# A decoder layer's last stage: one loop over 19 sorted tiles split into a loop of 19 and a loop of 16

**Profile.** How to read it: one execution, slowest core, us unless ns; L and a number is a source line. 1 busy time by engine, 2 the same in 40 slices (tenths; PEclk the granted TensorE clock), 3 DMA queues, 4 the chain that set the end, 5 groups by cost and what they waited for, 6 DMA issues and landing times.

```text
span 808.1 us, 14421 instructions
## 1 busy us (share of the span) xinstructions
PE 726.1 (90%) x4404; PEld 557.4 (69%) x4405; DVE 507.7 (63%) x1349; ACT 301.2 (37%) x599; POOL 221.8 (27%) x280
## 2 busy tenths in 40 slices
PE   4769989999999999999988746999999999999994
PEld 3646656677666776656654534888888888888883
DVE  3777886666866677566776542466566666656663
ACT  3514455525545246443466411222222222222220
POOL 0504333326333362343422240011111111111111
PEclk9959999999999999999999986999999999999999
DMA  8568453304543044420457110101010110110100
GB/s 244 154 183 222 118 132 79 80 0 132 152 108 78 0 131 128 133 57 21 131 134 254 56 66 13 27 24 38 15 37 26 39 39 26 39 39 26 38 27 3
DMA packets 41332, 65.69 MB, mean 81 GB/s; under 512 B 11207, under 2 KB 13255, under 8 KB 41296
## 3 DMA queue, kind: packets, MB, share of 16 engines
q1 hardware_dynamic: 36768, 56.85, 26.4%
q0 software_dynamic: 2800, 8.43, 2.8%
q10 hardware_dynamic: 1728, 0.01, 0.1%
HBM read 26.43 MB, written 14.46 MB: 51 GB/s over the span
## 4 chain that ended last, share of the span: by engine, by line
PE 74%; DVE 9%; issue 6%; POOL 4%; ACT 3%; DMA 3%; SPq 0%; POOLq 0%; DVEq 0%; ACTq 0%
PE A L459 12%; PE A L460 11%; PE A L461 11%; PE B L678 4%; PE num L564 4%; PE B L529 4%; PE C L551 4%; PE den L564 3%; PE num L459 2%; PE num L461 2%; PE num L460 2%; POOL rope L932 2%; PE C L461 2%; PE C L459 2%; PE C L460 2%
## 5 line engine op out<-in xcount | busy, mean ns | idle before, releaser
L459 PE MATMUL A<-arena 128*128 128x512 f32 (+2 forms) x472 | 179.6, 380 | 7.8 <-DVE arena L1301 2.9
L460 PE MATMUL A<-arena 128*128 128x512 f32 (+2 forms) x472 | 173.8, 368 | 0.0
L461 PE MATMUL A<-arena 128*128 128x512 f32 (+2 forms) x472 | 173.6, 368 | 0.0
L1077 DVE CUSTOM_DVE_ANT_0 B<-B,cst 128x128 f32<-128x128 f32 (+3 forms) x256 | 122.8, 509 | 79.4 <-PE B L529 74.8
L459 PEld LDWEIGHTS A<-arena 128*128 128x128 f32 x472 | 91.7, 194 | 28.3 <-issue 7.5
L1301 DVE TENSOR_TENSOR arena<-B,arena 128x512 fp32r<-128x512 f32 x77 | 53.0, 688 | 80.0 <-ACT arena L882 80.0
L796 ACT ACTIVATE probsA<-C 128x512 f32<-128x512 f32 (+1 forms) x128 | 62.6, 494 | 105.0 <-PE C L551 104.4
L461 PEld LDWEIGHTS A<-arena 128*128 128x128 f32 x472 | 90.9, 193 | 14.8
L460 PEld LDWEIGHTS A<-arena 128*128 128x128 f32 x472 | 91.6, 194 | 12.3
L551 PE MATMUL C<-arena 128*128 128x256 f32 (+2 forms) x256 | 91.0, 364 | 5.9 <-ACT probsB L796 3.0
L529 PE MATMUL B<-arena 96*128 96x256 f32 (+2 forms) x256 | 82.0, 365 | 14.9 <-DVE mx L1077 9.7
(11 more groups left out here) (154 smaller groups left out, 1321.7 us busy)
## 6 DMA issues: line engine op xcount, KB each, us to landing
arena<-rope SPq DMA_DIRECT2D x192, 128.0 KB, 2.5
probsB<-sorted_rows SPq DMA_DIRECT2D x20, 256.5 KB, 2.6
sorted_rows<-ybuf SPq DMA_DIRECT2D x20, 256.0 KB, 4.0
x_in<-in_x_dram SPq DMA_DIRECT2D x4, 1024.0 KB, 6.6
rows<-in_x_dram SPq DMA_DIRECT2D x4, 1024.0 KB, 7.4
x_in<-in_ctx_dram SPq DMA_DIRECT2D x2, 1024.0 KB, 8.0
rope<-in_ctx_dram SPq DMA_DIRECT2D x2, 1024.0 KB, 8.3
probsA<-in_L_attn_w_qkv_dram SPq DMA_DIRECT2D x2, 768.0 KB, 8.1
```

Of the source, the lines that this page charges most:

```text
L459: pe.matmul(o, l_hi, r_hi, start=first, stop=False)
L460: pe.matmul(o, l_hi, r_lo, start=False, stop=False)
L461: return pe.matmul(o, l_lo, r_hi, start=False, stop=last)
L1077: a = dve.tensor_tensor_reduce(scores, scores, mask[:, S - w:S], 1.0, -3.0e38, ALU.add, ALU.max, mx[:, qt, h:h + 1])
```

**Starting point.**

| | before |
|---|---|
| median of 3 runs | 808.37 us (805.52 to 808.49) |
| the profiled execution's own time | 810.1 us |
| its span | 808.1 us |
| mean granted TensorE clock | 0.962 |
| TensorE busy | 726.1 us (90%) |
| VectorE busy | 507.7 us (63%) |
| ScalarE busy | 301.2 us (37%) |
| GpSimd busy | 221.8 us (27%) |
| 480 to 500 us: TensorE busy, granted clock | 11.47 of 20 us, 0.59 |
| 600 to 700 us: TensorE, VectorE, ScalarE, GpSimd busy | 100.0, 61.9, 26.9, 16.8 us |
| 600 to 700 us: granted clock | 1.00 |

**Task.**

```python
x = layernorm(x + attention(x))                  # 16 heads, causal, rotary

# cross: ctx_2048 serves as Wg, Wu and Wd of four experts; the expert is chosen by token id
eid = minimum(clip(ids, 0, 24999) // 6250, 3)
g = silu(einsum('bsd,fd->bsf', x, W[e]));  u = einsum('bsd,fd->bsf', x, W[e])
y = einsum('bsf,df->bsd', g * u, W[e])           # kept where eid == e
x = layernorm(x + y)

# ffn
rw = softmax(top_2(x @ W_gate.T))
shared = relu(x @ W_up.T) @ W_down.T
x = layernorm(x + shared + sum(rw) * (x @ W_expert))
```

**Modification.** The loop over 19 tiles becomes two. The first (x_slot) does only the cross sublayer for the 19 padded tiles. Its rows of x2 go, by an indirect DMA of GpSimd, to a new DRAM tensor x2_rows at their compact places (sorted, but without padding; the place is computed in the sort and carried as one more column of each row). The second (f_slot) loads them back as 16 full tiles and does the ffn sublayer. x1 is loaded into three buffers in turn, of which ScalarE no longer copies one; x2 into two. Buffers of x2_out and places turn by three, token ids by two. Both gating products stay on VectorE, reading z from PSUM, with sq for the one between. The two norms have buffers of their own. The padding column is written by two DMAs instead of one.

```diff
--- before.py
+++ after.py
+    x2_rows = nc.dram_tensor("x2_rows", [NTOK, D + 1], F32).ap()
+    x2_v = x2_rows.rearrange("(t p) r -> t p r", p=P)
+    sorted_3 = sorted_rows[0:SORTED // 3 * 3 * P, :].rearrange("(t q p) r -> t q p r", p=P, q=3)
+    x2_2 = x2_rows.rearrange("(t q p) r -> t q p r", p=P, q=2)
...
+        x1_ring = [rows[:, k, 0:D + 2] for k in range(3)]
+        obuf = rows[:, 3, 0:D]
+        vv_flat = vv[:].rearrange("p a t d -> p (a t d)")
+        x2_out = [vv_flat[:, k * (D + 1):(k + 1) * (D + 1)] for k in range(3)]
         probsB_flat = probsB[:].rearrange("p h s -> p (h s)")
-        x1_in = probsB_flat[:, 0:ROW]
-        x1_res = probsB_flat[:, ROW:2 * ROW]
+        x2_ring = [probsB_flat[:, k * (D + 1):(k + 1) * (D + 1)] for k in range(2)]
...
+        def number(t, ring):
+            return ring * t[0] + t[1]
+
+        def place_in(t, ring):
+            return t[1] % ring
+
+        def turn(t, ring):
+            return t[0] + t[1] // ring
+
+        def later(value):
+            return not isinstance(value, int) or value > 0
...
+            def load_x1(t):
+
+                i, k = number(t, 3), place_in(t, 3)
+                if later(i - 2):
+                    hold(sp, sp_passed, x1_free, i - 2)
+                src = sorted_v[i, :, 0:D + 2] if isinstance(i, int) else sorted_3[bass.ds(t[0], 1), t[1], :, 0:D + 2].rearrange("o p r -> (o p) r")
+                sp.dma_start(x1_ring[k], src).then_inc(x1_loaded[k], 16)
+
+            def load_x2(t):
+
+                j, k = number(t, 2), place_in(t, 2)
+                if later(j - 1):
+                    hold(sp, sp_passed, e_read, j - 1)
+                hold(sp, sp_passed, x2_scattered, 16 * (j + E))
+                src = x2_v[j, :, :] if isinstance(j, int) else x2_2[bass.ds(t[0], 1), t[1], :, :].rearrange("o p r -> (o p) r")
+                sp.dma_start(x2_ring[k], src).then_inc(x2_loaded[k], 16)
+
+            for i in range(3):
+                load_x1((0, i))
+            with sp.Fori(1, SORTED // 3) as r:
+                for m in range(3):
+                    load_x1((r, m))
+            load_x1((0, SORTED - 1))
+            for j in range(2):
+                load_x2((0, j))
+            with sp.Fori(1, NTILE // 2) as r:
+                for m in range(2):
+                    load_x2((r, m))
+            sp.wait_ge(out_stored, 16 * NTILE)
 
 
...
+            def x1_transposes(t):
+                i, k = number(t, 3), place_in(t, 3)
+                pe.wait_ge(x1_loaded[k], 16 * turn(t, 3) + 16)
+                if later(i):
+                    pe.wait_ge(xt_read, i)
+                for k4 in range(KT):
+                    mm = pe.transpose(ringB[0][:, k4 * P:(k4 + 1) * P], x1_ring[k][:, k4 * P:(k4 + 1) * P], ident)
+                mm.then_inc(xt_done, 1)
+
+            def gu_transposes(t):
+                i = number(t, 3)
+                pe.wait_ge(gu_done, i + 1)
+                if later(i):
+                    pe.wait_ge(gt_read, i)
+                for k in range(KT):
+                    mm = pe.transpose(ringB[1][:, k * P:(k + 1) * P], gu[:, k * P:(k + 1) * P], ident)
+                mm.then_inc(gt_done, 1)
+
+            def z_part(t):
+                i = number(t, 3)
+                e = expert_of(t)
+                pe.wait_ge(xt_read, i + 1)
+                if later(i):
                     pe.wait_ge(gu_done, i)
                 times(z_bank[:], x1T_hi, x1T_lo, selected(e)).then_inc(z_done, 1)
 
-            def y_part(i, e, n):
-                pe.wait_ge(t_read, n + 1)
-                if not isinstance(i, int):
+            def y_part(t):
+                i = number(t, 3)
+                e = expert_of(t)
+                pe.wait_ge(gt_read, i + 1)
+                if later(i):
                     pe.wait_ge(y_read, i)
                 times(y_bank[:], guT_hi, guT_lo, selected(e)).then_inc(y_done, 1)
 
...
+            def u_part(t):
+                j = number(t, 2)
+                pe.wait_ge(xt_read, SORTED + j + 1)
+                if later(j):
+                    pe.wait_ge(relu_done, j)
                 times(u_bank[:], x2T_hi, x2T_lo, lambda k: (up_hi[:, k, :], up_lo[:, k, :])).then_inc(u_done, 1)
 
-            def e_part(i, half):
-                if half == 0:
-                    pe.wait_ge(e_read, i)
+            def e_part(t, half):
+                j = number(t, 2)
+                if half == 0 and later(j):
+                    pe.wait_ge(e_read, j)
                 times(ringC[half][:, 0:EH], x2T_hi, x2T_lo,
                       lambda k: (we_hi[:, k, half, :], we_lo[:, k, half, :])).then_inc(e_done, 1)
 
-            def d_part(i, n):
-                pe.wait_ge(t_read, n + 1)
-                pe.wait_ge(d_read, i)
+            def d_part(t):
+                j = number(t, 2)
+                pe.wait_ge(gt_read, SORTED + j + 1)
+                if later(j):
+                    pe.wait_ge(d_read, j)
                 times(d_bank[:], hT_hi, hT_lo, lambda k: (down_hi[:, k, :], down_lo[:, k, :])).then_inc(d_done, 1)
+
+            def x_slot(r, m):
+                z_part((r, m))
+                x1_transposes((r, m + 1))
+                y_part((r, m - 1))
+                gu_transposes((r, m))
+
+            def f_slot(r, m):
+                e_part((r, m), 0)
+                hid_transposes((r, m))
+                e_part((r, m), 1)
+                x2_transposes((r, m + 1))
+                d_part((r, m))
+                u_part((r, m + 1))
 
             pe.wait_ge(a_read, DVE_LOOP + DVE_BATCH * (NB - 1) + 2 + (E + 1) * KT + TT)
...
+            x1_transposes((0, 0))
+            z_part((0, 0))
+            x1_transposes((0, 1))
+            gu_transposes((0, 0))
+            with pe.Fori(0, SORTED // 3 - 1) as r:
+                for m in range(1, 4):
+                    x_slot(r, m)
+            for i in range(SORTED - 3, SORTED - 1):
+                x_slot(0, i)
+            z_part((0, SORTED - 1))
+            x2_transposes((0, 0))
+            y_part((0, SORTED - 2))
+            gu_transposes((0, SORTED - 1))
+            u_part((0, 0))
+            y_part((0, SORTED - 1))
+            f_slot(0, 0)
+            with pe.Fori(0, NTILE // 2 - 1) as r:
+                for m in range(1, 3):
+                    f_slot(r, m)
+            last = (0, NTILE - 1)
+            e_part(last, 0)
+            hid_transposes(last)
+            e_part(last, 1)
+            d_part(last)
...
+            def z_out(t):
+
+                i = number(t, 3)
                 act.wait_ge(z_done, i + 1)
+                if later(i):
+                    act.wait_ge(gu_done, i)
                 act.activation(silu, ringA[0][:], ACT.Sigmoid).then_inc(sig_done, 1)
...
+            def x2_out_rows(t):
+
+                i, k = number(t, 3), place_in(t, 3)
+                if later(i):
+                    pool.wait_ge(x2_scattered, 16 * i)
+                hold(pool, pool_passed, x2_ready, i + 1)
+                pool.indirect_dma_start(x2_rows, bass.IndirectOffsetOnAxis(ap=place_ring[:, k:k + 1], axis=0), x2_out[k], None,
+                                        bounds_check=NTOK - 1, oob_is_err=False).then_inc(x2_scattered, 16)
...
+            second_root((0, 0))
+            with pool.Fori(0, SORTED // 3) as r:
+                for m in range(3):
+                    x2_out_rows((r, m))
+                    second_root((r, m + 1))
+            x2_out_rows((0, SORTED - 1))
+            with pool.Fori(0, NTILE // 2) as r:
+                for m in range(2):
+                    third_root((r, m))
+                    store((r, m))
...
-            def tile_lo(n, odd, hi, lo):
-                dve.wait_ge(t_hi, n + 1)
-                dve.tensor_tensor(lo, ringB[odd][:].rearrange("p (k t) -> p k t", k=KT), hi.bitcast(F32), ALU.subtract).then_inc(t_read, 1)
...
+            def x_tile_lo(n, hi, lo):
+                dve.wait_ge(xt_hi, n + 1)
+                dve.tensor_tensor(lo, ringB[0][:].rearrange("p (k t) -> p k t", k=KT), hi.bitcast(F32), ALU.subtract).then_inc(xt_read, 1)
+
+            def g_tile_lo(n, hi, lo):
+                dve.wait_ge(gt_hi, n + 1)
+                dve.tensor_tensor(lo, ringB[1][:].rearrange("p (k t) -> p k t", k=KT), hi.bitcast(F32), ALU.subtract).then_inc(gt_read, 1)
+
+            def gated(t):
+
+                i = number(t, 3)
                 dve.wait_ge(sig_done, i + 1)
-                dve.tensor_tensor(silu, silu, ringA[0][:], ALU.mult).then_inc(silu_done, 1)
-                dve.wait_ge(silu_done, i + 1)
...
+                dve.tensor_tensor(sq, silu, ringA[0][:], ALU.mult).then_inc(z_read, 1)
+                dve.wait_ge(z_read, i + 1)
+                dve.tensor_tensor(gu, sq, ringA[0][:], ALU.mult).then_inc(gu_done, 1)
...
+            def second_sum(t):
+
+                i, k = number(t, 3), place_in(t, 3)
                 dve.wait_ge(y_done, i + 1)
-                dve.wait_ge(x1_copied, i + 1)
```

(283 more changed lines are left out.)

128 lines of the change are left out of this document (14 added, 114 removed).

**Estimate beforehand.** TensorE was taken as busy throughout the last stage, with x1's late-freed buffers pacing padded tiles after the change. Terms -29 + 43 + 3 = +17 us gave 825 us, 8 in 10 between 806 and 842, slower 0.85.

**Outcome.** Change in run time: +3.7%.

| | before | after |
|---|---|---|
| median, runs beside each other | 808.43 us | 837.25 us (835.07 to 840.73) |
| ratio, 95% interval | | 1.0366 (1.032 to 1.0412), slower |
| span of the profiled execution | 808.1 us | 833.3 us |
| mean granted TensorE clock | 0.962 | 0.944 |
| TensorE busy | 726.1 us | 717.3 us |

TensorE has less to do and the kernel takes 29 us longer. The page of after, its slices (tenths, 20.8 us each): TensorE busy and its granted clock.

The account below looks back on a forecast made before the run.

Parts of the forecast that it names:

- What the split removes from TensorE: Last stage, TensorE alone: 19 padded tiles at 6.3 us plus 16 full at 9.3, against 19 at 15.7; 29 us removed.
- The loop through the buffer: Padded tiles: x1's load waits for a buffer freed late; a turn of 9.0 us, 2.7 above TensorE's 6.3, sixteen times: +43.
- The granted clock: Padded tiles: the idle 2.7 us might lower TensorE's granted clock, making the kernel slower still; no size in the sum.
- Start, end and register loads: Last stage: register loads ahead of y, now behind a wait, and the drain between the two parts; +3 us, an estimate.
- The sum: Whole kernel: -29 + 43 + 3 = +17 us, predicted time 825 us.
- The way out on the other side: Padded tiles: x1's load released a product earlier, its wait inside TensorE's work; 29 us stand, 780 us; faster given 0.08.
- The load's price: Padded tiles, within the turn through x1's buffer: the load itself, counted at 2.6 us.

**Why the prediction held: a buffer freed too late, and a clock that fell with it.**

The main cause: splitting the last stage removed 28 us of TensorE's work, but with three buffers of x1 16 of the 19 padded tiles waited for a load that was issued only once the tile three before had been read out of its buffer. With six buffers, all else of the split kept (its loops written out, which by itself leaves the wait: 2.2 us in a written-out turn of the change), the kernel took 778.55 us instead of 837.25. That is 29 us faster than before the change, where the change is 29 us slower.

- **What the split removes from TensorE.** Forecast: 29 us, from 6.3 us a padded and 9.3 us a full tile against 15.7 in the one loop. Measured: 6.39, 9.24 and 15.64 us, so 19 x 15.64 - 19 x 6.39 - 16 x 9.24 = 28 us. Right; the kernel with six buffers shows it whole. No other engine came in the way: GpSimd's scatters and the loads of x2 ran beside TensorE.
- **The loop through the buffer.** Forecast: x1's transposes, y, gu's transposes and their low part, the second sum, then the load, 9.0 us a turn, 2.7 above TensorE's own work, paid 16 times: 43 us. Right in its members and their order: the waits view names the load for TensorE and the copy that frees the buffer for the load, and with matmuls put into the wait, which kept the clock at 1.00, the turn was 9.28 us. 2.9 us above TensorE's 6.39, over 15 turns, is 43 us, and the first of the 16 waits added 2.4: 46 us. The excess of the turn stands ahead of y, which started 0.9 us behind x1's transposes and not 0.4. The second sum with its copies, 0.72 us and not 0.9, gave some of it back.
- **The granted clock.** The step that missed. The prediction named a lower clock as a way to be slower still and gave it nothing in the sum. It fell in 12 of the 16 turns: 0.87 in the mean over the padded tiles against 1.00 with nine matmuls put into each wait. TensorE had been idle for 2.1 to 2.3 us when it fell; y then took 3.89 us or more instead of 2.88, and since y lies in the loop, the loop grew by as much: 1.0 us a turn in the mean, 15 us. The Trainium skill, "TensorE: Matmul & The Clock Gate", section "HAM oscillation — how this bites in real kernels", tells of a kernel whose every tile starts at the lower clock behind a wait for a DMA; by that, the trace agrees in 12 turns of 16, with this mean clock of 0.87. That kernel's waits are put at 3 to 5 us; here some of 2.2 us were followed by the lower clock.
- **Start, end and register loads.** Forecast: +3 us, an estimate, for register loads ahead of y and for the drain between the two loops. Wrong in sign for the loops: without its 19 steady turns of 15.64 us the last stage took 27.4 us before; without the steady turns of both loops and all waits with what followed them it took 21.1 after, so starting and ending took 6 us less. The later start of y, 0.5 us in each of 16 turns, is where the register loads would show; it is part of the 46 us.
- **The sum.** From the first transposes of the last stage to the end, the trace before took 324.6 us and that of the change 351.2: +27 = -28 + 46 + 15 - 6. The medians of whole runs give +29. The forecast was +17 (825 us): it lacked the 15 us of the clock and 3 of the loop, took 1 too much for the split, and stood 9 too high on start and end. So the 12 us between forecast and median are less than the step that was missed, because another miss went the other way; that part is luck.
- **The way out on the other side.** The prediction said that, if the load were released a product (2.8 us) earlier than it had read, the 29 us would stand, at 780 us. The release stood where it had been read. Moving it ahead of gu's low part, 1.7 us earlier, gave only 809.78 us, level with before: the turn was still 8.21 us, above TensorE's 6.39. A release three tiles earlier gave the 778.55; nothing between the two was run.
- **The load's price.** 2.7 us in the change. The Trainium skill, "DMA: Bandwidth & Descriptors", section "Anatomy of one DMA — SWDGE (gpsimd) path", puts a DMA at about 2.0 us fixed plus bytes at 436 GB/s; for 257 KB that is an estimate of 2.6 us. It is given for GpSimd's path and this load goes by the other; the 2.7 of the trace is near it. Most of such a price doesn't shrink with the bytes: transfers of 128 KB on the same queue, between two tiles in SBUF, took 2.5 us in the same trace. So it has to be hidden, not shortened.

**What to carry to other kernels.**

Count buffers by the way round: from the use that waits for a load, over all that the reader's engine has queued ahead of the read that frees the buffer, to the release and the load. If that, divided by the tiles that it spans, is longer than the work on a tile, the ring is too short, however idle the DMA engines look; here three buffers, where the way round spans one tile, gave 10.3 us a tile, and six, where it spans four, gave 6.4. By the same count four buffers would span two tiles: 9.3 / 2 = 4.6 us, under 6.4, so they might do; that is an estimate from the turn at the full clock, and only three and six were run. A split that makes the work on a tile shorter leaves less of it to hide the same way round: here the work fell from 15.6 to 6.4 us. And price an idle stretch of TensorE together with the matmuls behind it: 2.3 us of idle time in each tile cost another 1.0 us by the clock in the mean, because those matmuls stood in the loop.

**What the runs showed of the hardware.**

- A wait of TensorE of 2.1 to 2.4 us in each turn of 10.3 brought the granted clock to 0.87 in the mean: the lower level followed 12 of 16 such waits, and every fourth turn stayed at 1.00. Waits of 0.5 to 1.5 us in each turn of 8.2 (the release 1.7 us earlier) left it at 1.00 over 15 turns; behind the wait that came next, 1.7 us long, it was 0.69.
- Work whose result nobody reads made the kernel faster: nine matmuls in the wait of each padded tile, 837.25 to 824.72 us.
- Where TensorE had waited for x1 just before, y started about 0.9 us behind the start of x1's four transposes, at the full clock too; where it had not waited (six buffers), 0.35 us. In the change itself, y started 0.36 us behind the transposes of tile 2, which had not waited, and 0.85 to 0.97 us behind those that had, in turns written out as well as in the loop. A register load for the expert's number stands between the two, so it seems to be hidden only while TensorE has work queued. This was not tried by itself.
- Loads issued while a scatter of x2 was under way took 3.1 to 3.3 us in the median, others 2.6 to 2.7. That the scatter is what slows them was not tested by itself.
